# Haar wavelet block with attention: VectorE's work in the tail handed to GpSimd, one butterfly in PSUM, a fourth buffer for x

**Profile.** How to read it: one execution, slowest core, us unless ns; L and a number is a source line. 1 busy time by engine, 2 the same in 40 slices (tenths; PEclk the granted TensorE clock), 3 DMA queues, 4 the chain that set the end, 5 groups by cost and what they waited for, 6 DMA issues and landing times. The chain is left out here.

```text
span 2468.7 us, 30170 instructions
## 1 busy us (share of the span) xinstructions
PE 2326.2 (94%) x11109; PEld 2050.8 (83%) x11109; DVE 2185.0 (89%) x2836; ACT 1076.9 (44%) x1421; POOL 385.3 (16%) x345
## 2 busy tenths in 40 slices
PE   6999999999999999999999999999999999976886
PEld 5787789888898889888898888988898888965665
DVE  6877889898889988898898988999888998888998
ACT  3445544453444534354444544445344544323222
POOL 0110111111111111111111111111111111122333
PEclk9999999999999999999999999999999999988999
DMA  4455699999999999999999999999999999886787
GB/s 163 165 177 192 206 272 285 288 296 267 272 294 281 294 277 286 278 291 272 287 287 280 298 280 271 283 287 295 265 288 286 280 287 273 236 306 237 256 283 281
DMA packets 112615, 660.54 MB, mean 268 GB/s; under 512 B 17682, under 2 KB 18772, under 8 KB 112212
## 3 DMA queue, kind: packets, MB, share of 16 engines
q1 hardware_dynamic: 86260, 488.21, 51.8%
q0 software_dynamic: 26208, 170.41, 36.9%
HBM read 448.24 MB, written 210.33 MB: 267 GB/s over the span
## 5 line engine op out<-in xcount | busy, mean ns | idle before, releaser
L490 PE MATMUL pp<-y_hi,wp_hi 128*128 128x480 f32 (+1 forms) x1792 | 682.6, 381 | 86.9 <-DVE sd L786 52.5
L514 PE MATMUL pf<-x_hi,wf_hi 128*128 128x480 f32 (+1 forms) x1792 | 668.5, 373 | 17.8 <-DVE x_lo L747 14.8
L490 PE MATMUL pp<-y_lo,wp_hi 128*128 128x480 f32 (+1 forms) x1792 | 674.8, 377 | 0.0
L490 PE MATMUL pp<-y_hi,wp_lo 128*128 128x480 f32 (+1 forms) x1792 | 673.9, 376 | 0.0
L514 PE MATMUL pf<-x_lo,wf_hi 128*128 128x480 f32 (+1 forms) x1792 | 664.8, 371 | 0.0
L514 PE MATMUL pf<-x_hi,wf_lo 128*128 128x480 f32 (+1 forms) x1792 | 664.8, 371 | 0.0
L577 ACT ACTIVATE x_hi<-xin 128x1920 fp32r<-128x1920 f32 (+1 forms) x224 | 419.5, 1873 | 478.5 <-PE pf L514 473.7
L747 DVE TENSOR_TENSOR x_lo<-xin,x_hi 128x1920 fp32r<-128x1920 f32 (+1 forms) x224 | 461.4, 2060 | 168.9 <-ACT x_hi L577 168.9
L605 ACT ACTIVATE relu<-pp,t 128x480 f32<-128x480 f32 (+1 forms) x448 | 287.6, 642 | 436.9 <-PE pp L490 397.6
L490 PEld LDWEIGHTS pp<-y_hi,wp_hi 128*128 128x128 f32 x1792 | 344.7, 192 | 146.2 <-DVE sd L786 66.5
L804 DVE SCALAR_TENSOR_TENSOR xre<-sd,both 128x960 f32<-128x960 f32 (+1 forms) x364 | 410.1, 1169 | 6.1
(11 more groups left out here) (91 smaller groups left out, 1128.0 us busy)
## 6 DMA issues: line engine op xcount, KB each, us to landing
xin<-in_x_dram SPq DMA_DIRECT2D x160, 960.0 KB, 7.3
out_dram<-xre SPq DMA_DIRECT2D x160, 960.0 KB, 5.8
xre<-in_x_dram POOLq DMA_DIRECT2D x130, 960.0 KB, 9.7
xin<-in_x_dram SPq DMA_DIRECT2D x64, 800.0 KB, 7.3
out_dram<-xre SPq DMA_DIRECT2D x64, 800.0 KB, 5.0
xre<-in_x_dram POOLq DMA_DIRECT2D x52, 800.0 KB, 9.3
xre<-in_x_dram SPq DMA_DIRECT2D x30, 960.0 KB, 6.6
sigb<-sig_scratch SPq DMA_DIRECT2D x56, 400.0 KB, 8.1
```

Source lines behind the costliest of these rows:

```text
L490: mm = pe.matmul(pp[j][:, 0:n_px], w[:, kt, cols], y[:, s.pc, kt, 0:n_px], start=(kt == 0 and m == 0), stop=(kt == CT - 1 and m == 2))
L514: mm = pe.matmul(pf[o][:, 0:n_px].rearrange("p (y w) -> p y w", w=W2), w[:, i, q, o * P:(o + 1) * P], v[:, q % 2, :, q // 2, :], start=(i ...
```

**Timings so far.**

| what | before |
|---|---|
| median of 3 runs | 2475.22 us (2474.32 to 2479.94) |
| the profiled execution's own time | 2470.86 us |
| its span | 2468.7 us |
| busy over the span: PE | 2326.2 us (94%) |
| PEld | 2050.8 us (83%) |
| DVE | 2185.0 us (89%) |
| ACT | 1076.9 us (44%) |
| POOL | 385.3 us (16%) |
| DMA, mean over the span | 268 GB/s |

**Computes.**

```python
a, b, c, d = the four pixels of each 2x2 cell of x
wav   = concat([(a+b+c+d)/2, (a+b-c-d)/2, (a-b+c-d)/2, (a-b-c+d)/2], axis=1)   # 1024 x 80 x 80
fused = relu(bn1(conv1x1(wav, fusion_w) + fusion_b))                             # 256 x 80 x 80
sp    = sigmoid(conv7x7(concat([mean_c(fused), max_c(fused)]))) * fused
ch    = sigmoid(mlp(mean_hw(sp)) + mlp(max_hw(sp)))                              # one value per channel
ll, lh, hl, hh = split(relu(bn2(conv1x1(ch * sp, proj_w) + proj_b)), 4)
cell  = [[ll+lh+hl+hh, ll+lh-hl-hh], [ll-lh+hl-hh, ll-lh-hl+hh]] / 2
out   = cell + x
```

**Change tried.** In the tail only, but for the ring: (1) the second first-stage butterfly is written to the two PSUM banks of the fusion, `pfs`, and no longer to `sd`; the cells read one operand from SBUF and one from PSUM. (2) VectorE adds no x: GpSimd adds all of it (`sum_x`), in four instructions for each half. (3) Cells alternate between the two halves of `xin`, free by then. (4) From the second tile of the tail on, `y_lo` of the second 128 channels is made by GpSimd: ScalarE writes y in full precision to `y_last`, GpSimd subtracts `y_hi`. (5) GpSimd's waits for VectorE's `mult_done`, `xlo_ready` and `lo_ready` before it adds x are gone. (6) `xre` has four buffers in place of three, for the whole kernel, and the loads of x in the tail are issued one half earlier. `last_gate` moves from `xin` to `x_lo`.

```diff
--- before.py
+++ after.py
@@ -62,6 +62,7 @@
     PAD = KS // 2
     NK = 2 * KS
     GROUP = 32
+    RING = 4
     FIRST = [sum(ROWS[:t]) for t in range(TILES)]
     assert C == 2 * P and W2 == H2 <= P and sum(ROWS) == H2 == 2 * THIRD and PXM <= 512
     assert THIRD in FIRST and TILES % 2 == 0 and NPX % CPX == 0 and THIRD * W2 % CPX == 0 and NCH == 8
@@ -99,7 +100,7 @@
         xin = sb("xin", [P, CT, XPM])
         x_hi = sb("x_hi", [P, CT, XPM], F32R)
         x_lo = sb("x_lo", [P, CT, XPM], F32R)
-        xre = sb("xre", [P, 3, XPM])
+        xre = sb("xre", [P, RING, XPM])
         wf_hi = sb("wf_hi", [P, CT, 4, C], F32R)
         wf_lo = sb("wf_lo", [P, CT, 4, C], F32R)
         wp_hi = sb("wp_hi", [P, CT, OC], F32R)
@@ -108,7 +109,6 @@
         y_lo = sb("y_lo", [P, 2, CT, PXM], F32R)
         relu = sb("relu", [P, 2, PXM])
         sd = sb("sd", [P, 2, 2 * PXM])
-        cell = sb("cell", [P, XPM])
         sm = sb("sm", [P, PXM])
         sigb = sb("sigb", [P, CPX])
         maps = sb("maps", [H2, 2, W2 + 2 * PAD])
@@ -147,23 +147,27 @@
         taps = relu[0:W2, 1, 0:NK * KS]
 
 
-
-        last_gate = [xin[:, :, :].rearrange("p a b -> p (a b)")[:, 0:NPX // 2],
-                     x_hi[:, :, :].rearrange("p a b -> p (a b)").bitcast(F32)[:, 0:NPX // 2]]
+        cell = xin
+        y_last = sd[:, 1, 0:PXM]
+
+
+
+        last_gate = [v[:, :, :].rearrange("p a b -> p (a b)").bitcast(F32)[:, 0:NPX // 2] for v in (x_lo, x_hi)]
 
         stage = fused[:, 1, 2 * THIRD * W2:3 * THIRD * W2]
         stage2 = fused[:, 0, 2 * THIRD * W2:3 * THIRD * W2]
         fw = stage[:, 0:CT * 4 * C].rearrange("p (t q c) -> p t q c", t=CT, q=4)
         fh = xre[:, :, :].rearrange("p a b -> p (a b)")[:, 0:CT * 4 * C].rearrange("p (t q c) -> p t q c", t=CT, q=4)
         pw = stage2[:, 0:NB * C].rearrange("p (t c) -> p t c", t=NB)
-        tmp = cell[:, 0:4 * C].rearrange("p (q c) -> p q c", q=4)
+        tmp = xre[:, RING - 1, 0:4 * C].rearrange("p (q c) -> p q c", q=4)
         tmp2 = stage2[:, 8 * C:12 * C].rearrange("p (q c) -> p q c", q=4)
         vrows = stage2[0:5 * (CT + NB), 12 * C:12 * C + P]
         m1 = stage[0:HID, 8 * C:9 * C]
         m2 = stage[:, 9 * C:9 * C + CT * HID].rearrange("p (t h) -> p t h", t=CT)
 
         pp = [ctx.enter_context(nc.psum_tensor(f"pp{j}", [P, 512], F32)) for j in range(4)]
-        pf = [ctx.enter_context(nc.psum_tensor(f"pf{j}", [P, 512], F32)) for j in range(2)]
+        pfs = ctx.enter_context(nc.psum_tensor("pfs", [P, 1024], F32))
+        pf = [pfs[:, j * 512:(j + 1) * 512] for j in range(2)]
         pm = ctx.enter_context(nc.psum_tensor("pm", [P, 1024], F32))
         across_sum = pm[0:NPX // GROUP // 2, 0:2 * P]
         junk = pm[:, 0:CPX]
@@ -232,15 +236,16 @@
 
         hi_ready = sem("hi_ready")
         lo_ready = sem("lo_ready")
+        y_ready = sem("y_ready")
+        lo_pool = sem("lo_pool")
         p_psum = sem("p_psum")
         r_ready = sem("r_ready")
         sd_ready = sem("sd_ready")
         cell_ready = sem("cell_ready")
-        added_v = sem("added_v")
-        added_p = sem("added_p")
-        xre_landed = [sem(f"xre_landed{p}") for p in range(3)]
-        x_added = [sem(f"x_added{p}") for p in range(3)]
-        stored = [sem(f"stored{p}") for p in range(3)]
+        x_summed = sem("x_summed")
+        xre_landed = [sem(f"xre_landed{p}") for p in range(RING)]
+        x_added = [sem(f"x_added{p}") for p in range(RING)]
+        stored = [sem(f"stored{p}") for p in range(RING)]
 
         LL, LH, HL, HH = range(4)
 
@@ -277,17 +282,20 @@
 
         def uses(g, by_dma):
 
-            return sum(adding(*divmod(n, 2)) == by_dma for n in range(g % 3, g + 1, 3))
-
-        def residual(eng, ops, kc, i, hand, added):
-
-            g = 2 * kc + i
-            n = 2 * px_of(kc)
-            part_of = slice(hand * n, (hand + 1) * n)
-            eng.wait_ge(xre_landed[g % 3], 16 * uses(g, False))
-            eng.wait_ge(cell_ready, 2 * (g + 1))
-            x_part = xre[:, g % 3, part_of]
-            ops.tensor_tensor(x_part, x_part, cell[:, part_of], ALU.add).then_inc(added, 1)
+            return sum(adding(*divmod(n, 2)) == by_dma for n in range(g % RING, g + 1, RING))
+
+        def pooled(kc):
+
+            return kc + LAG - 1 >= NT
+
+        def lowers(kc):
+
+            return sum(1 if pooled(n) else CT for n in range(kc + 1))
+
+        def wait_lower(eng, kc):
+            eng.wait_ge(lo_ready, lowers(kc))
+            if pooled(kc):
+                eng.wait_ge(lo_pool, kc + LAG - NT)
 
         block = ctx.enter_context(nc.Block())
 
@@ -318,17 +326,16 @@
                 g = 2 * kc + i
                 if g == 0:
                     sp.wait_ge(wf_psum, 4)
-                need(sp, stored[g % 3], 16 * (g // 3))
-                sp.dma_start(xre[:, g % 3, 0:4 * px_of(kc)], dram(x_v, kc, i)).then_inc(xre_landed[g % 3], 16)
+                need(sp, stored[g % RING], 16 * (g // RING))
+                sp.dma_start(xre[:, g % RING, 0:4 * px_of(kc)], dram(x_v, kc, i)).then_inc(xre_landed[g % RING], 16)
 
             def store(kc, i):
                 g = 2 * kc + i
                 if adding(kc, i):
-                    sp.wait_ge(x_added[g % 3], 16 * uses(g, True))
+                    sp.wait_ge(x_added[g % RING], 16 * uses(g, True))
                 else:
-                    sp.wait_ge(added_v, plain_upto(g))
-                    sp.wait_ge(added_p, plain_upto(g))
-                sp.dma_start(dram(out_v, kc, i), xre[:, g % 3, 0:4 * px_of(kc)]).then_inc(stored[g % 3], 16)
+                    sp.wait_ge(x_summed, plain_upto(g))
+                sp.dma_start(dram(out_v, kc, i), xre[:, g % RING, 0:4 * px_of(kc)]).then_inc(stored[g % RING], 16)
 
             def load_sig(s, c):
                 if c == 0:
@@ -349,8 +356,8 @@
                     load_x(s.k + 2, 0)
                 if s.c and not s.c_is_first:
                     store(s.kc - 1, 1)
-                if s.c and not adding(s.kc, 1):
-                    load_residual(s.kc, 1)
+                if s.c_next and not adding(s.kn, 0):
+                    load_residual(s.kn, 0)
                 if s.phase in GATED and s.a:
                     load_sig(s, GATED[s.phase][1])
                 if s.load_second:
@@ -364,8 +371,8 @@
                     store_sig(s)
                 if s.c:
                     store(s.kc, 0)
-                if s.c_next and not adding(s.kn, 0):
-                    load_residual(s.kn, 0)
+                if s.c_next and not adding(s.kn, 1):
+                    load_residual(s.kn, 1)
                 if s.phase == 0:
                     sp.wait_ge(map_stored, 32 * (s.nb + 1))
                     need(sp, conv_psum, s.nb)
@@ -386,8 +393,8 @@
             for s in slots:
                 body(s)
             store(NT - 1, 1)
-            for p in range(3):
-                sp.wait_ge(stored[p], 16 * len(range(p, 2 * NT, 3)))
+            for p in range(RING):
+                sp.wait_ge(stored[p], 16 * len(range(p, 2 * NT, RING)))
 
         @block.gpsimd
         def _(gp):
@@ -417,33 +424,47 @@
 
                 g = 2 * kc + i
                 gp.wait_ge(cell_ready, 2 * (g + 1))
-                nc.gpsimd.dma_start(xre[:, g % 3, 0:4 * px_of(kc)], dram(x_v, kc, i), accum_op=ALU.add
-                                    ).then_inc(x_added[g % 3], 16)
+                nc.gpsimd.dma_start(xre[:, g % RING, 0:4 * px_of(kc)], dram(x_v, kc, i), accum_op=ALU.add
+                                    ).then_inc(x_added[g % RING], 16)
+
+            def lower(kc):
+
+                n_px = px_of(kc)
+                gp.wait_ge(y_ready, kc + LAG - NT)
+                gp.wait_ge(hi_ready, CT * (kc + 1))
+                nc.gpsimd.tensor_tensor(y_lo[:, kc % 2, 1, 0:n_px], y_last[:, 0:n_px],
+                                        y_hi[:, kc % 2, 1, 0:n_px].bitcast(F32), ALU.subtract).then_inc(lo_pool, 1)
+
+            def sum_x(kc, i):
+                g = 2 * kc + i
+                gp.wait_ge(xre_landed[g % RING], 16 * uses(g, False))
+                gp.wait_ge(cell_ready, 2 * (g + 1))
+                for n in range(4):
+                    part_of = slice(n * px_of(kc), (n + 1) * px_of(kc))
+                    x = xre[:, g % RING, part_of]
+                    ins = nc.gpsimd.tensor_tensor(x, x, cell[:, g % 2, part_of], ALU.add)
+                ins.then_inc(x_summed, 1)
 
             def body(s):
+                if s.phase == LAST and pooled(s.kc):
+                    lower(s.kc)
                 if s.c and not s.c_is_first:
                     if adding(s.kc - 1, 1):
                         add_x(s.kc - 1, 1)
                     else:
-                        if not s.load_next and s.phase and s.phase - 1 in GATED:
-                            gp.wait_ge(mult_done, CT * (NCH * s.nb + GATED[s.phase - 1][1] + 1))
-                        residual(gp, nc.gpsimd, s.kc - 1, 1, 1, added_p)
+                        sum_x(s.kc - 1, 1)
                 if s.turn:
```

(56 more changed lines are left out.)

**Predicted.** VectorE was taken to bound the last 21 tiles, with GpSimd next at about 11.3 us per six-row tile. Tile savings of 40 us, less 5 at gate and turn and 1.5 at the end, gave 2475 - 34 = 2441 us, range 2424 to 2460.

**After the run.** Faster: a run takes 1.5% less time than it did.

The kernel takes 2437.61 us (median of 4 runs, 2435.14 to 2441.42), against 2477.41 us (4 runs, 2474.32 to 2479.94) before: a ratio of 0.9853, with a 95% interval of 0.9828 to 0.9877. It is faster by 30 to 43 us. The profiled execution took 2437.94 us, its span is 2436.1 us; for the kernel before these were 2470.86 and 2468.7 us, so that the two traces account for 33 us of the difference. The other 6 to 7 us between the medians are not explained: the part before the tail ended at 2155 to 2165 us in the profiles of this document, in no order by kernel, and the range of the ratio covers both numbers.

A forecast was written before the change was run, and what follows sets the result against it.

The forecast's parts named there:

- The main cause: Last 21 tiles, some 300 us: VectorE is the limit, busy 48.84 of 50 us, and loses two adds of 1.21 us per six-row tile.
- The steady tile: Six-row tile of the tail: from 13.49 us to 11.5 us, 2.0 us saved.
- The main step: Six-row tile: VectorE loses two adds of 1.21 us and one y_lo of about 0.7, 3.1 us, which leaves 10.4.
- the next limit: Six-row tile: GpSimd's nine instructions of 1.13 us make 10.2 us, about 11.3 with the y_lo hold-up, starts and waits.
- VectorE's remaining y_lo: Six-row tile: with both operands in SBUF it should hold GpSimd up by about 0.7 us.
- The tiles with a gate: Four gated tiles: GpSimd is also held up by the gate; 5 us taken off for this and the channel-gate turn together.
- the turn to the channel gate: The turn to the last image's channel gate: latency that stays, within the 5 us taken off together with the gated tiles.
- The sum: Whole kernel: fifteen six-row tiles at 2.0 us and six five-row tiles at 1.7 save 40 us; 34 net, giving 2441 us.
- The end: Behind the last cells: GpSimd now adds all of x, 1.5 us more.
- The fourth buffer: Part before the tail: full of TensorE work, which a fourth buffer should not move.
- DMA limit: Six-row tile: the DMA needs at most 13.49 x 0.83 = 11.2 us.
- The strongest way to the other side: Tail: VectorE's cells hold GpSimd up despite PSUM, 16 us per tile, kernel near 2520 us; chance of slower 0.07.

**Why the prediction was right, and where its steps missed.**

**The outcome.** The prediction was 2441 us, within 2424 to 2460; the kernel took 2437.61 us, against 2477.41 before. The main cause is the one it named: VectorE bounded the tail (the last 21 tiles), and it lost its share of adding x (two adds of 1.2 us in each tile). With VectorE adding half of x again, and all the rest of the change in place, the kernel took 2467.9 us, 0.2% under the kernel before the change, and a six-row tile 13.43 us in place of 11.53 (13.49 before).

**The steady tile.** 11.5 us was forecast for a tile of six rows and 11.53 measured. The main step holds: without its two adds and one of its two y_lo VectorE needs 10.4 us. What comes on top of it was taken from the wrong engine. The forecast had GpSimd as the next limit, at 11.3 us, with VectorE at 10.4. It was VectorE: no wait shows in its tile, while GpSimd waited 0.40 us per tile for it. The estimate that VectorE's remaining y_lo would hold GpSimd up by 0.7 us had one direction only. In the trace it is VectorE that pays more: y_lo takes 1.60 us, about 0.9 more than the 0.71 it takes undisturbed, and GpSimd's next four adds 5.19 in place of 4.81. 10.4 plus 0.9, plus 0.24 for the gaps that the two adds leave ahead of the cells, is the measured tile. GpSimd's own sum came out at the forecast 11.3 (48.82 of 50 us busy) by misses that cancel: its instructions of 480 elements take 1.20 us and not 1.13, nine of them per tile, and it loses 0.4 us to VectorE's y_lo and not 0.7. When VectorE made all of y_lo, GpSimd had 1.2 us less and the tile was 0.68 us longer, which settles which engine set the pace. So the forecast of the tile is close in part by luck.

**The tiles with a gate.** In four tiles VectorE also applies the last image's spatial gate. The step that GpSimd is held up there, with 5 us off for this and the turn to the channel gate together, had the wrong engine and was too small. These tiles were to keep a saving, and the stretch from the first gate to the pooling took 61.1 us after and 60.9 before. The gate instructions have both operands in SBUF, and took turns with GpSimd's adds: ten of the sixteen took 1.8 to 2.0 us in place of 0.98. The change had taken away the waits that kept GpSimd off them. With these waits put back the stretch took 54.6 us, and the whole tail 7.3 us less; the kernel took 2429.0 us, 0.9826 of the 2470.3 of the kernel before beside it, where the change as it was made has 0.9853.

**The turn to the channel gate.** This is the place where the last image's values per channel are made and its projection begins. It was taken as latency that stays. A part of it did not stay. VectorE before, then VectorE after (start us, us), at this place:

```profile
2273.22 2.95 DVE L827 SCALAR_TENSOR_TENSOR y_lo<-fused,ch,y_hi 128x480 fp32r<-128x480 f32 x2
2280.86 0.72 DVE L784 SCALAR_TENSOR_TENSOR sd<-pp,nbias,relu 128x480 f32<-128x480 f32 x1 [4.69 <-PE pp L490]
```

```profile
2269.37 1.46 DVE L861 SCALAR_TENSOR_TENSOR y_lo<-fused,ch,y_hi 128x480 fp32r<-128x480 f32 x1
2275.25 0.72 DVE L819 SCALAR_TENSOR_TENSOR sd<-pp,nbias,relu 128x480 f32<-128x480 f32 x1 [4.42 <-PE pp L511]
```

From the pooling to the first butterfly behind the turn it is 2280.86 - 2263.58 = 17.3 us before and 2275.25 - 2262.86 = 12.4 after. VectorE has no adds in that path any more (three of 0.98 us before), and one y_lo in place of two (1.46 us in place of 2.95). The wait for TensorE behind it did stay: 4.69 and 4.42 us.

**The sum, stretch by stretch.** The pooling is the end of the gate's work. Behind it the saving of 31.9 us is made up of 4.9 us at the turn, 28.2 us in the fourteen tiles of the last image, less 1.2 us at the end. The fourteen tiles lasted from 2280.9 to 2462.0 us before and from 2275.3 to 2428.2 after; ten six-row tiles at 1.96 us are 19.6 of it, which leaves about 2.2 for each of the four five-row tiles (2.0 and 1.7 were forecast). The end, from the last cells to the end of the span, was forecast at 1.5 us more: it was 2468.7 - 2462.0 = 6.7 us and is 2436.1 - 2428.2 = 7.9. In the seven tiles ahead of them 8.4 us were forecast, with the 5 us taken off, and 6.9 came: 2.2 ahead of the gate, where VectorE waited for the gate's map in both kernels, -0.2 beside the gate, and 4.9 at the turn. So the sum of 34 us, against 33.9 us of the tail in the traces, is right in part by luck: too much was expected at the gate and ahead of it, and too little at the turn and in the short tiles. The medians lie 39.8 us apart; the 6 us more are not explained.

**The fourth buffer.** The prediction spoke only of the part before the tail, where it expected nothing: that part took 2158.3 us before and 2159.6 after. For the tail it counted a DMA limit of 11.2 us per tile by bandwidth and took the loads of x to arrive in time. They do, but with the fourth buffer and the earlier loads: with three buffers and the loads in their old order GpSimd waited 33.7 us for x, the tail was 16.9 us longer, half of its gain, and the kernel took 2460.6 us. Which of the two brings it, the buffer or the order of the loads, was not separated.

**The strongest way to the other side.** The prediction put it near 2520 us, should VectorE's cells hold GpSimd up although one operand is in PSUM. They do not: they took 1213 ns beside GpSimd and 1216 before. With both operands in SBUF they took 1889 ns, a tile 15.0 us, and the kernel 2490.6 us (one run), more than before the change. The Trainium skill, "SBUF — State Buffer", section "Who interferes with whom", states that a VectorE instruction with two SBUF inputs contends with a GpSimd instruction that reads SBUF, that one with at most one, outside its 2-port modes, does not, and that the two engines' shared ports are an exclusive lock, held by the one issued first for the whole instruction. The traces agree on all three: 1889 ns for the cells with both operands in SBUF, 1213 with one of them in PSUM, and for the lock a gate instruction of 0.98 us alone, 2.01 beside adds of 1.2 us and 3.04 beside adds of twice the length.

**What to carry to other kernels.**

Before work goes from VectorE to GpSimd, list VectorE's instructions with both operands in SBUF that will run beside it: each costs up to one whole instruction of GpSimd, here 0.9 us per tile, and 1.0 us for each gate instruction that met one. Put one operand of the frequent ones into PSUM, keep GpSimd's instructions short or make it wait where many of the others come together, and count the wait on the engine that is the limit. And when a bound falls, look again at what was just in time: the loads that were good enough for a tile of 13.5 us were late for one of 11.5, and would have cost half of the gain in the tail.

**What the runs showed of the hardware.**

- A VectorE instruction with both operands in SBUF and GpSimd's adds exclude each other by whole instructions, and neither starves: with both busy they take turns one by one (gate 0.98 us alone, 2.01 beside instructions of 480 elements, 3.04 beside 960).
- Cells of 960 elements with one operand in PSUM and a butterfly written to PSUM cost VectorE nothing extra: 1213 against 1216 ns for the cells, 717 against 711 ns for the butterflies. Cells with both operands in SBUF took 1889.
- The same load and store traffic ran at 342 GB/s with the DMA busy for 0.95 of the time, where it had run at 290 GB/s and 0.83: it was the kernel that had asked for less.
